# Reordering the lead-in of an audio-tower kernel: TensorE's groups and totals before the state sums, ScalarE's passes spread over more steps

## Chip, cores and metric

One core of a Trainium2 chip. The metric is device time in microseconds, the median of several executions.

## What is computed

Eight batches of 750 x 256 tokens go through three layers, cut here to what matters:

```python
h = relu(layernorm(pairs(x)) @ W.T + b)                  # (8, 375, 256)
u, delta, BC = split(layernorm(h) @ W_in.T)              # u through a 4-tap convolution, delta through softplus
for t in range(375):                                     # 32 states per channel
    s = s * exp(delta[t] * A) + B[t] * u[t]
    y[t] = (s * C[t]).sum(states)
h = h + (y + u * D) @ W_out.T
g = sigmoid(layernorm(h) @ Wg + bg); g = g * (g > 0.5)   # 8 experts
h = h + sum(g[e] * (relu(layernorm(h) @ W1[e] + b1[e]) @ W2[e] + b2[e]) for e in range(8))
```

## The kernel before

Channels or tokens lie on the partitions, one batch is in work at a time, and each batch has a mixer (the states) and 64 expert steps; in the steady part, the mixer of the next batch runs beside the experts of this one. Ahead of that stands the lead-in, steps -6 to 69 of the first batch's mixer, in which the 16 expert weight tensors (8 experts, two each) are also turned into pairs of 16-bit tensors. For each state VectorE multiplies, scans along time and weighs by C (GpSimd weighs every third state), ScalarE makes the decay, and in the lead-in TensorE sums the states into PSUM by an identity matrix. For each weight tensor ScalarE squares (with a sum per partition), TensorE adds that sum over the partitions, ScalarE copies the total out, GpSimd makes the scale of it, ScalarE writes the high part and the scaled copy, GpSimd subtracts in two halves (VectorE does tensors 2 and 8 whole), and the buffer is loaded anew. Each engine runs its own list in order, and the step numbers (`at_tensor`, `at_state`, the `TO_...` offsets) set only the order within an engine's list: engines meet by semaphores, and a wait holds back all that stands behind it.

Of the kernel before, what the change touches and what calls it, by code (L numbers as in the profile page):

```python
# [20 lines left out]
NS = 32  # L21
# [4 lines left out]
E = 8  # L26
# [26 lines left out]
AT_STATE, STATE_STEPS, EARLY = -4, 60, 6  # L53
# [20 lines left out]
BEHIND = set(AT_OUT + AT_T2 + AT_B2) | {AT_GATE, AT_WT}  # L74
assert len({s % 64 for s in AHEAD | BEHIND}) == len(AHEAD) + len(BEHIND)

TO_TOTAL, TO_HIGH, TO_COPY, TO_LOW = 2, 4, 5, (6, 7)
AT_BIAS, AT_HIDDEN = 12, 57


def at_state(n):
    return AT_STATE + (n * STATE_STEPS) // NS


def at_add(n):

    return at_state(n) + (3 if n < 3 else 1 if n >= NS - 3 else 2)
# [24 lines left out]

def at_tensor(t):

    return 0 if t == 1 else 1 + (t - 2) * 50 // (2 * E - 2)


BY_VECTOR = (2, 8)
# [5 lines left out]
    return sum((k in BY_POOL) == pool for k in range(n + 1))  # L124


AT_LOAD = {6: 9, 7: 9, 8: 10, 9: 13, 10: 17, 11: 21, 12: 31, 13: 35, 14: 38, 15: 42}

# [6 lines left out]
def build(nc, x, x_t, tok_w, tok_b, chan, win, wout, bg, w1, w2, b2, out):  # L137
    with ExitStack() as ctx:
# [179 lines left out]
        def wait_weighed(eng, n):  # L318

            if n in BY_POOL:  # L320
                eng.wait_ge(S["pool_weighed"], done_by(n, True))
            else:
                eng.wait_ge(S["weighed"], 2 * done_by(n, False))
# [98 lines left out]
        def _(pe):  # L422
# [123 lines left out]
            def release():  # L546

                while held:
                    out, b, s = held.pop()
                    out(b, s)  # L550

            def chore(b, s):

                if s in BEHIND:
                    release()
                    behind(b, s)
                    if not (isinstance(b, int) and b == 0 and s in (AT_OUT[0], AT_T2[0])):
                        held.append((behind_out, b, s))

            def chore_ahead(b, s):  # L560

                if s in AHEAD:
                    release()
                    ahead(b, s)
                    held.append((ahead_out, b, s))
# [14 lines left out]
            def add_state(n):  # L580

                wait_weighed(pe, n)
                for h in range(DH):
                    last = mm(y_sum[:, h, :], ident[:, :], hs[:, n % SL, h, :], start=(n == 0), stop=(n == NS - 1))  # L584
                last.then_inc(S["y_added"], 1)
# [79 lines left out]
            pe.wait_ge(S["u_padded"], DH)  # L665
            pe.wait_ge(S["dx_ready"], DH)
            for t in range(-EARLY, TURN):
                for n in range(NS):
                    if t == at_add(n):
                        add_state(n)  # L670
                chore(0, t)
                chore_ahead(1, t)
                for n in range(1, 2 * E):
                    if t == at_tensor(n) + TO_TOTAL:
                        total(n)
                if t == 3:
                    pe.wait_ge(S["total_ready"], 2)
                    total_bias()
                if t == 5:
                    pe.wait_ge(S["bias_total"], 1)  # L680
# [12 lines left out]
        def _(act):  # L693
# [193 lines left out]
            def prepare(s):  # L887

                for t in range(1, 2 * E):
                    if t in AT_LOAD and s == AT_LOAD[t]:  # L890
                        load_weights(t)
                    if s == at_tensor(t) and t > 1:
                        square_weights(t)
                    if s == at_tensor(t) + TO_TOTAL:
                        total_out(t)
                    if s == at_tensor(t) + TO_HIGH:
                        weight_high(t)
                    if s == at_tensor(t) + TO_COPY:
                        scale_weights(t)


# [14 lines left out]
            for t in range(-EARLY, TURN):  # L916
                if t == AT_T2[0]:
                    lows_done(act, 2 * E)
                mixer(0, t, True, 0)
                if 64 - EARLY <= t <= 64 + behind_first(-1):  # L920
                    mixer(1, t - 64, True, 1)
                if t == 0:
                    weight_high(0)
                    square_weights(1)
                    scale_weights(0)
                prepare(t)
                if t == 4:
                    act.wait_ge(S["bias_psum"], 1)
                    fn(ssr[:, 2, :], total_b, ACT.Copy, scale=WCAP ** -2,
                       bias=1e-30).then_inc(S["bias_total"], 1)  # L930
# [19 lines left out]
        def _(dve):  # L950
# [246 lines left out]
            def batch(b, par, more, after):  # L1197

                soon = isinstance(b, int) and b == 1
                if after:  # L1200
                    residual(b - 1, 1 - par)
                drive(b, 0, 0)
                for n in range(NS):
                    if n > 0:
                        weigh(b, n - 1, 1)
                    for j in range(NT):
                        if more and n == H_STATS[j] + 1:
                            variance(b + 1, j)
                    if more and n == X_VAR:
                        x_variance(b + 1)  # L1210
                    scan(b, n, 0)
                    drive(b, n, 1)
                    if soon and n == FIRST_ROWS:
                        residual_rows(b - 1, 1 - par)
                    for j in range(NT):
                        if more and n == TOK_SUM[j]:
                            token_sum(b + 1, 1 - par, j)
                        if more and n == H_ROWS[j]:
                            normalise(b + 1, 1 - par, j)
                    weigh(b, n, 0)  # L1220
                    if n == 0:
                        y_begin(b)
                    if after and n == (FIRST_GATE_SUM if soon else GATE_SUM):
                        gate_sum(b - 1)
                    for j in range(NT):
                        if more and n == TOK_SUM[j]:
                            token_relu(b + 1, 1 - par, j)
                        if more and n == H_STATS[j]:
                            stats(b + 1, 1 - par, j)
                    for k in range(RF * NT):  # L1230
                        if more and n == X_HALVES[k]:
                            x_stats(b + 1, k)
                    scan(b, n, 1)
                    for j in range(NT):
                        if more and n == H_STATS[j]:
                            moments(b + 1, j)
                        if more and n == X_HALVES[RF * j + RF - 1]:
                            x_moments(b + 1, j)
                    if after and not soon and n == X2_ROWS:
                        residual_rows(b - 1, 1 - par)  # L1240
                    if after and n == (FIRST_LOW if soon else X2_LOW):
                        rows_low(b - 1, 1 - par)
                    if after and n == (FIRST_GATE_ROWS if soon else GATE_ROWS):
                        gate_rows(b - 1)
                    if n < NS - 1:
                        drive(b, n + 1, 0)
                    for t in BY_VECTOR:
                        if isinstance(b, int) and b == 0 and n == (at_tensor(t) + TO_HIGH - AT_STATE) * NS // STATE_STEPS + 1:
                            weight_low(t)
                weigh(b, NS - 1, 1)  # L1250
                if isinstance(b, int) and b == 0:
                    dve.wait_ge(S["weighed"], 2 * done_by(NS - 1, False))
                    dve.sem_inc(S["weighed"], 2 * len(BY_POOL))
                if more:
                    boundary(b + 1)
# [47 lines left out]
        def _(pool):  # L1303
# [133 lines left out]
            for t in range(-EARLY, TURN):  # L1437
                mixer(0, t, True, 0)
                if 64 - EARLY <= t <= 64 + behind_first(-1):
                    mixer(1, t - 64, True, 1)  # L1440
                if t == 1:
                    for half in range(2):
                        weight_low(0, half)
                for n in range(1, 2 * E):
                    if t == at_tensor(n) + TO_LOW[1]:
                        weight_low(n, 1)
                    if t == at_tensor(n) + TO_TOTAL:
                        weight_scale(n)
                    if t == at_tensor(n) + TO_LOW[0]:
                        weight_low(n, 0)  # L1450
                if t == AT_BIAS:
                    bias_norms()
                if t == AT_HIDDEN:
                    hidden_scales()
                    lows_done(pool, 2 * E)
                    for n in range(2):
                        last = g.memset(hp[n][:, :, T:HW], 0.0)
                    last.then_inc(S["hpad_zeroed"], 1)
# [55 lines left out]
```

## Time and profile before

| what | value |
|---|---|
| median of 3 runs | 1407.61 us (1407.28 to 1408.67) |
| profiled execution's own time | 1409.29 us |
| its span in the trace | 1407.4 us |
| TensorE matmul, share of the span | 1260.6 us, 90% |
| VectorE | 1109.6 us, 79% |
| ScalarE | 1096.8 us, 78% |
| GpSimd | 1076.2 us, 76% |

The shares are means over the whole span; the change acts in about its first 190 us, so the stretches of that part count.

### The profile page before, as it was taken

What the parts mean: (1) busy time and instruction counts of PE and PEld (TensorE: products, weight loads), DVE (VectorE), ACT (ScalarE), POOL (GpSimd) and SP (SyncE); (2) the same over time, 40 slices, a digit from 0 to 9 for tenths busy, and PEclk for the clock granted to TensorE, in tenths of its full rate; (3) what the DMA queues carried; (4) which work ended last, traced back from release to release, by engine and by line L of the source; (5) the groups of instructions that cost most, each with busy time, mean ns of one, the idle gap of its engine ahead of it and who ended that gap; (6) DMA issues with size and microseconds to landing.
All of it is one profiled execution on the core that took longest, in us unless ns stands there. A gap on an engine that the chain in (4) does not pass through costs nothing. (4 is left out here: it accounts for less than half of the span.)

```text
span 1407.4 us, 27487 instructions
## 1 busy us (share of the span) xinstructions
PE 1260.6 (90%) x8572; PEld 906.1 (64%) x8572; DVE 1109.6 (79%) x1975; ACT 1096.8 (78%) x2021; POOL 1076.2 (76%) x1054
## 2 busy tenths in 40 slices
PE   6456566989999999999899998999999999999997
PEld 4234334667767676767677776777676776777775
DVE  3787769999899989997999799998999799920000
ACT  2786856778878888788888887888888888966674
POOL 1365555978788878897899888887888789975554
PEclk8657677999999999999999999999999999999999
DMA  8475523433243424432443244342434244400000
GB/s 262 115 241 146 165 59 93 114 94 99 73 118 94 106 67 116 101 100 59 117 128 89 75 100 119 86 104 68 112 102 99 56 105 109 105 1 12 1 1 12
DMA packets 99000, 134.57 MB, mean 96 GB/s; under 512 B 9700, under 2 KB 96167, under 8 KB 98846
## 3 DMA queue, kind: packets, MB, share of 16 engines
q1 hardware_dynamic: 92286, 122.23, 33.8%
q10 hardware_dynamic: 6560, 10.49, 2.3%
q8 instruction: 72, 1.18, 0.3%
q14 instruction: 82, 0.67, 0.2%
HBM read 128.84 MB, written 3.84 MB: 94 GB/s over the span
## 5 line engine op out<-in xcount | busy, mean ns | idle before, releaser
L611 PE MATMUL O<-w_hi,fa 128*128 128x256 f16 x3072 | 576.7, 273 | 36.0 <-POOL fa L1359 35.2
L1359 POOL TENSOR_TENSOR fa<-fa 128x375 f16<-128x375 f32 x512 | 448.5, 889 | 119.9 <-ACT fa L830 118.6
L1161 DVE TENSOR_TENSOR_SCAN V<-decay,V 128x375 f32<-128x375 f32 x492 | 457.7, 930 | 32.5 <-ACT decay L809 32.0
L828 ACT ACTIVATE fa<-Z,hb_s,zs 128x375 f32<-128x375 f32 x512 | 344.3, 672 | 150.2 <-PE Z L597 149.3
L1347 POOL TENSOR_TENSOR y<-y,hs 128x750 f32<-128x750 f32 x224 | 369.7, 1650 | 86.9 <-DVE hs L1174 86.9
L611 PE MATMUL O<-w_lo,fa 128*128 128x256 f16 x1536 | 418.5, 272 | 0.0
L611 PEld LDWEIGHTS O<-w_hi,fa 128*128 128x128 f16 x3072 | 300.4, 98 | 112.3 <-POOL fa L1359 55.4
L830 ACT ACTIVATE fa<-Z,hb_s,zs 128x375 f16<-128x375 f32 x512 | 345.0, 674 | 2.4 <-PE O L611 2.4
L809 ACT ACTIVATE decay<-dl,chan_s 128x374 f32<-128x374 f32 x512 | 284.0, 614 | 6.8 <-DVE V L1161 6.0
L1150 DVE TENSOR_TENSOR V<-brow,V 128x375 f32<-128x375 f32 x512 | 268.8, 525 | 16.6 <-DMA brow<-bc_kept 16.6
L1174 DVE TENSOR_TENSOR hs<-crow,V 128x375 f32<-128x375 f32 x492 | 262.5, 534 | 2.0 <-DMA crow<-bc_kept 1.5
L597 PE MATMUL Z<-fa,w_hi 128*128 128x375 f16 x1024 | 246.5, 323 | 4.2 <-issue 4.2
L597 PE MATMUL Z<-x2a,w_hi 128*128 128x375 f16 x1024 | 248.7, 325 | 1.1 <-ACT fa L830 0.6
L611 PEld LDWEIGHTS O<-w_lo,fa 128*128 128x128 f16 x1536 | 149.7, 97 | 36.5
L597 PE MATMUL Z<-x2a,w_lo 128*128 128x375 f16 x512 | 166.4, 325 | 0.0
L597 PE MATMUL Z<-fa,w_lo 128*128 128x375 f16 x512 | 165.3, 323 | 0.0
L1370 POOL TENSOR_TENSOR fa<-fa 125x256 f32<-125x256 f32 x192 | 144.4, 780 | 2.3 <-ACT fa L839 2.3
L584 PE MATMUL Z<-hs,ident 128*128 128x375 f32 x128 | 76.4, 740 | 67.7 <-DVE hs L1174 37.1
L597 PEld LDWEIGHTS Z<-fa,w_hi 128*128 128x128 f16 x1024 | 99.5, 98 | 54.4 <-issue 10.3
L597 PEld LDWEIGHTS Z<-x2a,w_hi 128*128 128x128 f16 x1024 | 99.9, 99 | 52.9 <-issue 7.4
L584 PEld LDWEIGHTS Z<-hs,ident 128*128 128x128 f32 x128 | 32.3, 277 | 95.9 <-DVE hs L1174 34.0
L839 ACT ACTIVATE fa<-O,gcur 125x256 f32<-125x256 f32 x192 | 76.9, 482 | 2.7 <-PE O L611 2.7
(172 smaller groups left out, 1034.6 us busy)
## 6 DMA issues: line engine op xcount, KB each, us to landing
brow<-bc_kept SPq DMA_DIRECT2D x256, 187.5 KB, 3.1
crow<-bc_kept SPq DMA_DIRECT2D x256, 187.5 KB, 3.1
x_tok<-in_x SPq DMA_DIRECT2D x42, 125.0 KB
xu<-in_x_t SPq DMA_DIRECT2D x21, 250.0 KB, 3.4
fa<-in_w ACTq DMA_DIRECT2D x4, 1024.0 KB, 5.7
w_hi<-in_w ACTq DMA_DIRECT2D x3, 1024.0 KB, 5.2
w_lo<-in_w ACTq DMA_DIRECT2D x3, 1024.0 KB, 5.6
out<-fa SPq DMA_DIRECT2D x8, 375.0 KB
```

Of the source, the lines that this page charges most:

```text
L584: last = mm(y_sum[:, h, :], ident[:, :], hs[:, n % SL, h, :], start=(n == 0), stop=(n == NS - 1))
L597: last = mm(Z[:, s % ZR, 0:T], w1p[wp][:, e, k, j * 128:(j + 1) * 128], x2[par][xp][:, k, :], start=(n == 1), stop=(n == 3 * DH))
L611: last = mm(O[:, b, cols], hp[hq][:, s % HR, t * P:t * P + 128], w2p[wp][:, e, j, :], start=(j == 0 and n == 0 and t != 1), stop=(j == HJ ...
L809: fn(decay[:, n % DR, h, 1:T], dl[:, h, 1:T], ACT.Exp, scale=a_s[:, h, n:n + 1]).then_inc(S["decay_ready"], 1)
L828: fn(h32[:, s % HR, :], Z[:, s % ZR, 0:T], ACT.Relu, **args)
L830: fn(hp[0][:, s % HR, 0:T], Z[:, s % ZR, 0:T], ACT.Relu, **args).then_inc(S["relu_done"], 1)
L1150: v.tensor_tensor(drv[:, h, :], brow[:, n % 2, :], u[:, h, :], ALU.mult).then_inc(S["driven"], 1)
L1161: v.tensor_tensor_scan(kept, decay[:, n % DR, h, :], drv[:, h, :], 0.0, ALU.mult, ALU.add).then_inc(S["scan_done"], 1)
L1174: v.tensor_tensor(hs[:, n % SL, h, :], crow[:, n % 2, :], drv[:, h, :], ALU.mult).then_inc(S["weighed"], 1)
L1347: g.tensor_tensor(y[:, :, :], y[:, :, :], hs[:, n % SL, :, :], ALU.add).then_inc(S["y_added"], 1)
L1359: g.tensor_tensor(hp[1][:, s % HR, 0:T], h32[:, s % HR, :], hp[0][:, s % HR, 0:T], ALU.subtract).then_inc(S["lo_done"], 1)
L1370: g.tensor_tensor(acc[:, t, :], acc[:, t, :], tmp[:, t, :], ALU.add).then_inc(S["acc_done"], 1)
```

## The change

The state sums of TensorE come one step later (but for the last three) and stand behind the next batch's groups and the weight totals in each step. For a weight tensor, the steps from the square to the total's copy, the high part, the scaled copy and the lower halves grow from 2, 4, 5, 6 and 7 to 4, 7, 8, 9 and 10 (tensors 12 to 15: 3, 5, 6, 7 and 8). The squares of tensors 2 to 11 come up to three steps earlier, those of 12 to 15 at steps of their own; the loads, and the total of the bias, move by up to five steps.

```diff
--- before.py
+++ after.py
@@ -74,7 +74,8 @@
 BEHIND = set(AT_OUT + AT_T2 + AT_B2) | {AT_GATE, AT_WT}
 assert len({s % 64 for s in AHEAD | BEHIND}) == len(AHEAD) + len(BEHIND)
 
-TO_TOTAL, TO_HIGH, TO_COPY, TO_LOW = 2, 4, 5, (6, 7)
+TO_TOTAL, TO_OUT, TO_HIGH, TO_COPY, TO_LOW = 2, (4, 3), (7, 5), (8, 6), ((9, 7), (10, 8))
+CLOSE = 12
 AT_BIAS, AT_HIDDEN = 12, 57
 
 
@@ -112,7 +113,12 @@
 
 def at_tensor(t):
 
-    return 0 if t == 1 else 1 + (t - 2) * 50 // (2 * E - 2)
+    return (34, 38, 43, 46)[t - CLOSE] if t >= CLOSE else 0 if t == 1 else 1 + (t - 2) * 46 // (2 * E - 2)
+
+
+def place_of(t, offsets):
+
+    return at_tensor(t) + offsets[t >= CLOSE]
 
 
 BY_VECTOR = (2, 8)
@@ -124,7 +130,7 @@
     return sum((k in BY_POOL) == pool for k in range(n + 1))
 
 
-AT_LOAD = {6: 9, 7: 9, 8: 10, 9: 13, 10: 17, 11: 21, 12: 31, 13: 35, 14: 38, 15: 42}
+AT_LOAD = {6: 4, 7: 11, 8: 12, 9: 15, 10: 18, 11: 21, 12: 30, 13: 35, 14: 38, 15: 41}
 
 
 
@@ -665,15 +671,15 @@
             pe.wait_ge(S["u_padded"], DH)
             pe.wait_ge(S["dx_ready"], DH)
             for t in range(-EARLY, TURN):
-                for n in range(NS):
-                    if t == at_add(n):
-                        add_state(n)
-                chore(0, t)
                 chore_ahead(1, t)
                 for n in range(1, 2 * E):
                     if t == at_tensor(n) + TO_TOTAL:
                         total(n)
-                if t == 3:
+                for n in range(NS):
+                    if t == at_add(n) + (n < NS - 3):
+                        add_state(n)
+                chore(0, t)
+                if t == 4:
                     pe.wait_ge(S["total_ready"], 2)
                     total_bias()
                 if t == 5:
@@ -891,11 +897,11 @@
                         load_weights(t)
                     if s == at_tensor(t) and t > 1:
                         square_weights(t)
-                    if s == at_tensor(t) + TO_TOTAL:
+                    if s == place_of(t, TO_OUT):
                         total_out(t)
-                    if s == at_tensor(t) + TO_HIGH:
+                    if s == place_of(t, TO_HIGH):
                         weight_high(t)
-                    if s == at_tensor(t) + TO_COPY:
+                    if s == place_of(t, TO_COPY):
                         scale_weights(t)
 
 
@@ -924,7 +930,7 @@
                     square_weights(1)
                     scale_weights(0)
                 prepare(t)
-                if t == 4:
+                if t == 5:
                     act.wait_ge(S["bias_psum"], 1)
                     fn(ssr[:, 2, :], total_b, ACT.Copy, scale=WCAP ** -2,
                        bias=1e-30).then_inc(S["bias_total"], 1)
@@ -1245,7 +1251,7 @@
                     if n < NS - 1:
                         drive(b, n + 1, 0)
                     for t in BY_VECTOR:
-                        if isinstance(b, int) and b == 0 and n == (at_tensor(t) + TO_HIGH - AT_STATE) * NS // STATE_STEPS + 1:
+                        if isinstance(b, int) and b == 0 and n == (place_of(t, TO_HIGH) - AT_STATE) * NS // STATE_STEPS + 1:
                             weight_low(t)
                 weigh(b, NS - 1, 1)
                 if isinstance(b, int) and b == 0:
@@ -1442,11 +1448,11 @@
                     for half in range(2):
                         weight_low(0, half)
                 for n in range(1, 2 * E):
-                    if t == at_tensor(n) + TO_LOW[1]:
+                    if t == place_of(n, TO_LOW[1]):
                         weight_low(n, 1)
-                    if t == at_tensor(n) + TO_TOTAL:
+                    if t == place_of(n, TO_OUT):
                         weight_scale(n)
-                    if t == at_tensor(n) + TO_LOW[0]:
+                    if t == place_of(n, TO_LOW[0]):
                         weight_low(n, 0)
                 if t == AT_BIAS:
                     bias_norms()
```

## Rows read from the trace of the kernel before

**Rows 1.** Windows: stretch, length, busy PE, PEld, DVE, ACT, POOL (instructions), clock, DMA, GB/s.

```profile
38.00:70.00 32.00, 15.27 (x32) 7.48 (x32) 25.03 (x44) 23.97 (x34) 11.04 (x8) 0.67 0.47 117
70.00:100.00 30.00, 16.62 (x29) 8.94 (x30) 24.93 (x43) 25.79 (x31) 19.67 (x12) 0.50 0.78 230
100.00:130.00 30.00, 18.54 (x48) 11.06 (x47) 24.83 (x43) 25.16 (x31) 19.42 (x14) 0.73 0.55 164
130.00:160.00 30.00, 16.94 (x38) 10.26 (x38) 19.89 (x38) 22.23 (x28) 14.30 (x11) 0.67 0.60 176
```

**Rows 2.** Waits, 38 to 215 us: waiter, releaser: total us, times, longest.

```profile
ACT ssr L863 <- PE O L573: 12.1, 7, 2.9
...
ACT h L702 <- PE C L435: 5.1, 3, 2.9
...
ACT w_hi L870 <- POOL s_w L1385: 3.4, 3, 1.8
```

**Rows 3.** Groups of instructions, 38 to 192 us: GpSimd's lower halves, mean in ns.

```profile
L1397 POOL TENSOR_TENSOR w_lo<-fa,w_hi 128x1024 f16<-128x1024 f32 x10 | 21.2, 2129 | 6.3 <-ACT fa L878 6.3
```

## Prediction

> The change acts only on the lead-in, in which the first batch's 32 states are scanned while ScalarE prepares sixteen weight tensors; the batches behind it keep their order. From 38 to 160 us, 122 us, ScalarE is busy for 97.2 us and VectorE for 94.7 us, so ScalarE is the fuller engine but stands idle for 24.8 us, and neither is at its floor [rows 1].
>
> No work is removed: the same passes, totals and additions run. What moves is who waits. ScalarE runs in order, so a total that has not come holds back the decays behind it and, through them, the scans. It waits 12.1 us for totals, which TensorE has queued behind state sums, 5.1 us for token products of the next batch, queued likewise, and 3.4 us for the scale from GpSimd [rows 2]. With these groups in front and ScalarE's passes two to three steps further back, most of these 20.6 us of waiting can go. Not all of it comes out at the end: VectorE must also close its own 27.3 us of idle time, its additions come a step later, and only the stretch before the last states counts, since the last tensor ends at the same steps as before. I take about half, 10 us, and as the experts start once the lead-in ends, it passes to the end almost whole: 1407.6 - 10 = 1398 us.
>
> The strongest way to the other side: the lower halves now run one step before ScalarE issues the reload of the same buffer, for seven tensors, where it was two or three, so a late GpSimd would block ScalarE at the issue; a half of 2.13 us at each of seven reloads [rows 3] is 15 us, which less 12 us won gives 1411 us.
>
> I forecast 1398 us, between 1388 and 1408 us; faster 0.75, within 0.2% 0.13, slower 0.12.

## The result and the profile after

The changed kernel takes 1391.03 us (median; 1390.24 to 1392.07) against 1407.55 us before (now the median of four runs): a ratio of 0.9879, with a 95% interval of 0.9864 to 0.9895, or 16.5 us less. The forecast of faster, 1398 us within 1388 to 1408 us, holds, but the gain was put at 10 us.

The windows of the changed kernel, with the columns and stretches of [rows 1]:

```profile
38.00:70.00 32.00, 17.27 (x35) 9.46 (x36) 26.90 (x48) 24.91 (x32) 8.91 (x7) 0.59 0.57 156
70.00:100.00 30.00, 20.67 (x36) 9.87 (x36) 26.82 (x44) 26.89 (x33) 25.25 (x16) 0.56 0.70 212
100.00:130.00 30.00, 20.94 (x60) 13.34 (x59) 28.29 (x47) 28.66 (x37) 20.27 (x14) 0.80 0.63 195
130.00:160.00 30.00, 18.78 (x42) 10.05 (x42) 24.01 (x44) 27.45 (x32) 22.62 (x16) 0.72 0.65 197
```

In the same 122 us, ScalarE is now busy for 107.9 us instead of 97.2 and VectorE for 106.0 instead of 94.7. The work is the same, so it is done sooner. Between the same events, from just ahead of the first decay to the last scaled copy, the two kernels show (before first, the changed kernel second; same columns):

```profile
39.00:199.00 160.00, 92.91 (x206) 50.80 (x206) 119.01 (x202) 126.58 (x156) 86.06 (x58) 0.67 0.55 154
```

```profile
37.70:181.00 143.30, 92.95 (x206) 51.16 (x206) 119.44 (x202) 125.29 (x155) 87.10 (x58) 0.69 0.59 172
```

ScalarE's busy time is 126.6 and 125.3 us, its idle time 33.4 and 18.0 us. VectorE's idle time falls from 41.0 to 23.9 us. The stretch is 16.7 us shorter; ScalarE's idle time gives 15.4 us of that, and its busy time, at 155 instead of 156 instructions, the other 1.3 us.

ScalarE's waits in that stretch of the changed kernel, those of 0.5 us and more (waiter, releaser: total, times, longest):

```profile
ACT decay L815 <- DVE V L1167: 4.3, 2, 2.2
ACT decay L815 <- POOL w_lo L1403: 3.6, 2, 2.0
ACT xT L735 <- PE C L458: 2.2, 2, 1.5
ACT up L728 <- PE C L458: 1.7, 1, 1.7
ACT w_lo L884 <- POOL w_lo L1403: 1.5, 1, 1.5
ACT ssr L869 <- POOL w_lo L1403: 1.2, 1, 1.2
ACT ssr L935 <- PE O L584: 1.1, 1, 1.1
ACT w_hi L876 <- POOL s_w L1391: 1.1, 2, 0.6
ACT h L708 <- PE C L441: 0.5, 1, 0.5
ACT decay L815 <- DVE dl L1070: 0.5, 1, 0.5
...
```

Against [rows 2]: the 12.1 us at weight totals are gone from the list (what is left is 1.1 us at the bias total), the token products hold ScalarE for 0.5 us instead of 5.1, the scale from GpSimd for 1.1 instead of 3.4. New are 6.3 us (3.6 + 1.5 + 1.2) behind GpSimd's lower halves, where ScalarE issues a reload and the old contents are still being read. The halves of the group in [rows 3] take as long as there (2127 instead of 2129 ns; another group of ten went from 2128 to 2337 ns):

```profile
L1403 POOL TENSOR_TENSOR w_lo<-fa,w_hi 128x1024 f16<-128x1024 f32 x9 | 19.1, 2127 | 2.4 <-ACT fa L884 2.4
```

### The profile page after: what moved, and what is told of

Read it like the earlier page. It is cut to its first block and busy times, and to the rows that moved or that the text cites. A ratio compares the mean times of both kernels' runs of the same rounds, so it can differ in the third digit from the quotient of the medians.

```text
span 1388.4 us, 27487 instructions
## 1 busy us (share of the span) xinstructions
PE 1261.6 (91%) x8572; PEld 906.9 (65%) x8572; DVE 1108.4 (80%) x1975; ACT 1095.4 (79%) x2021; POOL 1077.3 (78%) x1054
## 5 line engine op out<-in xcount | busy, mean ns | idle before, releaser
L1156 DVE TENSOR_TENSOR V<-brow,V 128x375 f32<-128x375 f32 x512 | 269.3, 526 | 17.1 <-DMA brow<-bc_kept 17.1
L617 PEld LDWEIGHTS O<-w_lo,fa 128*128 128x128 f16 x1536 | 150.0, 98 | 37.1 <-issue 0.2
```

Of the source, the lines that this page charges most:

```text
L617: last = mm(O[:, b, cols], hp[hq][:, s % HR, t * P:t * P + 128], w2p[wp][:, e, j, :], start=(j == 0 and n == 0 and t != 1), stop=(j == HJ ...
L1156: v.tensor_tensor(drv[:, h, :], brow[:, n % 2, :], u[:, h, :], ALU.mult).then_inc(S["driven"], 1)
```

## What held the kernel before

The prediction showed ScalarE's waits and not what TensorE did meanwhile. These are, between the events named above, TensorE's waits at the state sums (line 584 before, 590 after), the waits of ScalarE at groups of the next batch that the prediction left out, and VectorE's waits at the scans (waiter, releaser: total, times, longest), first before, then with the change:

```profile
PE Z L584 <- DVE hs L1174: 37.1, 14, 10.3
PE Z L584 <- POOL hs L1328: 25.4, 8, 8.0
...
ACT up L722 <- PE C L452: 3.8, 1, 3.8
ACT xT L707 <- PE C L445: 3.6, 2, 2.6
...
ACT xT L729 <- PE C L452: 0.9, 1, 0.9
...
DVE hs L1161 <- issue: 11.4, 4, 4.2
DVE V L1161 <- ACT decay L809: 7.2, 5, 3.5
```

```profile
PE Z L590 <- DVE hs L1180: 24.7, 9, 11.7
PE Z L590 <- POOL hs L1334: 10.0, 6, 4.2
...
DVE V L1167 <- ACT decay L815: 8.3, 6, 3.1
DVE hs L1167 <- issue: 2.0, 1, 2.0
```

The timeline of the kernel before, in steps 31 to 33 of the lead-in (start us, duration, engine, line, operation, tiles; in brackets the idle time before it and its releaser):

```profile
130.41 2.00 ACT L878 ACTIVATE w_lo<-w_lo,s_w 128x2048 f32<-128x2048 f32 x1
...
132.19 2.87 PE L584 MATMUL Z<-hs,ident 128*128 128x375 f32 x4 [4.80 <-DVE hs L1174]
...
134.86 0.43 PE L573 MATMUL O<-ssq,fa 128*128 128x1 f32 x2
...
135.14 3.24 PE L435 MATMUL C<-tokw_s,xu 128*125 128x256 f32 x8
...
135.32 0.17 ACT L863 ACTIVATE ssr<-O 128x1 f32<-128x1 f32 x1 [2.90 <-PE O L573]
...
138.43 0.47 ACT L702 ACTIVATE h<-C,xrs 125x256 f32<-125x256 f32 x1 [2.94 <-PE C L435]
138.80 1.09 ACT L809 ACTIVATE decay<-dl,chan_s 128x374 f32<-128x374 f32 x2
...
139.48 0.93 DVE L1161 TENSOR_TENSOR_SCAN hs<-decay,V 128x375 f32<-128x375 f32 x1 [3.81 <-issue]
...
143.96 1.09 ACT L809 ACTIVATE decay<-dl,chan_s 128x374 f32<-128x374 f32 x2
...
144.66 0.94 DVE L1161 TENSOR_TENSOR_SCAN V<-decay,V 128x375 f32<-128x375 f32 x1 [1.53 <-ACT decay L809]
```

TensorE stands idle for 4.80 us until VectorE has weighed a state, adds it, and only then does the total and the token product queued behind it. ScalarE, done at 132.4, waits 2.90 us for that total, then 2.94 us for the product, which itself takes 3.24 us, and its next two decays come at 138.80. VectorE's scan stands for 3.81 us. The profile names no releaser for it, but it is the scan of state 20 and the decay at 138.80 is the decay of that state: the scan starts 0.68 us after it, as the scan at 144.66 starts 0.70 us after its own decay, to which the profile does put the wait. The sum that its state buffer needs, that of state 16, was done by then, as TensorE added state 18 at 132.19. The end by the state's own decay holds for the other three scans without a named releaser too (decays at 154.16, 169.24 and 186.42, scans at 154.85, 169.93 and 187.10), so all 11.4 us are waits for late decays. One stop of TensorE thus stops ScalarE, and through it VectorE, which brings the next state late.

## Experiments

Each ratio is to the kernel before as measured beside the run: there it took 1411.6 us for the first four runs and 1411.3 us for the last two, against 1407.6 us beside the changed kernel. So times of different runs are compared by their ratios. The expectations are in times on the scale of 1407.6 us. The start of the chip's work differs between profiles (the first decay begins between 37.8 and 41.3 us), so for each kernel the lead-in is also given from the first decay to the copy of the first batch's output projection: 170.8 us before (39.10 to 209.94), 154.6 us with the change (37.82 to 192.39).

### TensorE's new order alone

The kernel before, with this one edit:

```diff
-                for n in range(NS):
-                    if t == at_add(n):
-                        add_state(n)
-                chore(0, t)
                 chore_ahead(1, t)
                 for n in range(1, 2 * E):
                     if t == at_tensor(n) + TO_TOTAL:
                         total(n)
+                for n in range(NS):
+                    if t == at_add(n) + (n < NS - 3):
+                        add_state(n)
+                chore(0, t)
```

> The kernel before with TensorE's new order alone (the next batch's groups and the weight totals in front of the state sums, these a step later); ScalarE's and GpSimd's steps, the loads and the bias as before. Theory: before the change ScalarE lost its time behind TensorE's state sums, 12.1 us at totals and 13.4 us at groups of the next batch (5.1 + 3.6 + 3.8 + 0.9), and either half of the change lifts much of that, so about 1397 us, with ScalarE's wait for totals under 5 us. Rival 1, the distance between ScalarE's passes is what counts: 1403 us or more, the wait for totals still near 12 us, since a total asked for two steps behind its square meets GpSimd's and VectorE's lag in any order. Rival 2, the order is what counts: 1391 to 1393 us.

Measured: 1397.2 us, a ratio of 0.9900 (0.9880 to 0.9919); the lead-in takes 157.5 us. Its ScalarE waits:

```profile
ACT w_hi L870 <- POOL s_w L1385: 9.9, 5, 3.5
ACT decay L809 <- DVE V L1161: 3.2, 2, 2.2
ACT up L722 <- PE C L452: 2.8, 1, 2.8
ACT w_hi L858 <- issue: 2.1, 1, 2.1
ACT xT L707 <- PE C L445: 2.0, 2, 1.5
...
```

No total holds ScalarE any more, and all its waits for TensorE fall from 25.5 to 4.8 us. In their place it waits 9.9 us for GpSimd's scale: the high part that uses it follows the total's copy by only two steps here, by three with the change. Rival 1 is out. The theory's 1397 us would be a ratio of 0.9925, just outside the interval; rival 2's 1391 to 1393 us, 0.9882 to 0.9896, lie inside it. The next run takes the theory's other half away.

### The greater distance alone

The changed kernel with the edit above turned back; steps, loads and bias as in the change.

> The changed kernel with TensorE's old order (state sums at their old step and first, then the groups, then the totals); all else of the change stays, the greater distance between ScalarE's passes, the loads and the bias. Theory: the totals now have two more steps to come, so ScalarE's wait for them goes nearly to zero, but the groups of the next batch still stand behind state sums: about 1397 us, with some 10 us of waits of ScalarE for the groups left. Rival 1, distance is what counts: 1391 to 1393 us. Rival 2, order is what counts: 1403 us or more.

Measured: a ratio of 0.9994 (0.9977 to 1.001), no gain; lead-in 170.7 us. Its ScalarE waits:

```profile
ACT h L708 <- PE C L441: 10.8, 3, 6.2
ACT decay L815 <- POOL w_lo L1403: 7.6, 2, 5.4
ACT xT L713 <- PE C L451: 5.6, 2, 3.8
ACT decay L815 <- DVE V L1167: 3.5, 2, 2.2
ACT xT L735 <- PE C L458: 2.6, 1, 2.6
ACT up L728 <- PE C L458: 2.4, 1, 2.4
ACT ssr L869 <- PE O L579: 1.6, 1, 1.6
...
```

As expected the wait for totals falls, from 12.1 to 1.6 us. But the waits for groups of the next batch grow from 13.4 to 21.4 us, so ScalarE still waits 23.0 us for TensorE: most of the wait moved to the next thing that stands behind the same stop. Another 7.6 us are new, at decays behind a reload that waits for GpSimd's lower halves, which the kernel before does not have; the run can't tell the two apart, but in the whole change, with 6.3 us of the same waits, the gain is there. The theory that either half lifts much of it has fallen; the order counts.

### State sums at their old steps, but behind groups and totals

The changed kernel with the step more taken back:

```diff
-                    if t == at_add(n) + (n < NS - 3):
+                    if t == at_add(n):
```

> The changed kernel with the state sums at their old steps, still behind the groups and totals of each step. Theory: what counts is who stands in front within a step, so the step more is worth little: 1391 us, within 2 us. Rival: the step more is the part that counts, as a sum of a state that VectorE or GpSimd has not weighed holds back all groups and totals of the next steps: 1396 us or more, with ScalarE waiting for TensorE again.

Measured: a ratio of 0.9935 (0.9918 to 0.9952); lead-in 162.0 us. The totals no longer hold ScalarE, the groups do, for 15.5 us (10.1 us at token products). The rival holds: the step more is worth about as much as the place within the step. Both are the same thing, the sum set further back in TensorE's list.

### Totals alone in front

The kernel before with the loop over `total(n)` moved ahead of the loop over `add_state(n)`, and nothing else.

> The kernel before with the weight totals alone moved in front of the state sums of the same step; the groups of the next batch stay behind them, sums at their old steps, no other change. Theory: ScalarE's 12.1 us of waiting for totals fall to 5 us or less and about 6 us come out at the end, 1401 us; the groups' waits stay. Rival 1 (distance counts): 1406 to 1409 us, the total's wait only moves to another place. Rival 2 (the order as a whole counts): close to the time of the kernel with the order alone.

Measured: a ratio of 0.9988 (0.9976 to 1.0), lead-in 168.5 us. ScalarE's wait for totals falls to 7.9 us, for groups it rises to 15.9 us (7.8 + 4.2 + 3.9): 23.8 us together. The theory's 1401 us, a ratio of 0.9953, has fallen. Rival 1's 1406 to 1409 us fit, but its reason, the distance, was tested by the run above and gave nothing; rival 2, a time close to that of the new order alone, is out. A total in front of the sum of its own step still has the sums of all earlier steps ahead of it.

### State sums another step later

The changed kernel with

```diff
-                    if t == at_add(n) + (n < NS - 3):
+                    if t == at_add(n) + (n < NS - 3) + (n < NS - 4):
```

> The changed kernel with the state sums of states 0 to 27 a further step later in TensorE's list (two steps instead of one; state 28 keeps one, the last three none). Theory now: what cost the time before was TensorE standing at the sum of a state not yet weighed, with groups and totals behind it; the changed kernel has only 5.7 us of ScalarE's waits for TensorE left up to 181 us, so at most 4 us more come, a ratio to the kernel before of 0.985 to 0.988. Rival 1, the gain is proportional to the lag of the sums (about 8 us for each place further back so far): 0.982 or less. Rival 2, the buffers of the states come free too late (four slots), VectorE's scans wait for sums: 0.990 or more, with more than the 2.0 us of VectorE's unexplained waits at the scans into the state buffers.

Measured: a ratio of 0.9885 (0.9852 to 0.9919); lead-in 158.0 us. No further gain, so a gain in proportion to the lag is excluded. ScalarE's waits for TensorE (4.5 + 2.1 + 1.4 = 8.0 us) do not fall below those of the changed kernel, and its waits behind GpSimd's lower halves are 11.0 us. VectorE's waits without a named releaser at scans are 1.1 us, and they too end with a decay; no wait of VectorE's is put down to a sum of TensorE's, so the state buffers do not run out either.

### Later loads

The changed kernel with four loads a step later:

```diff
-AT_LOAD = {6: 4, 7: 11, 8: 12, 9: 15, 10: 18, 11: 21, 12: 30, 13: 35, 14: 38, 15: 41}
+AT_LOAD = {6: 5, 7: 12, 8: 12, 9: 16, 10: 18, 11: 21, 12: 31, 13: 35, 14: 38, 15: 41}
```

> The changed kernel with the loads of weight tensors 6, 7, 9 and 12 issued one step later, those at which ScalarE stood blocked for 6.3 us in all (1.2, 1.5, 1.6 and 2.0 us) until GpSimd had done the lower halves. Theory: ScalarE's waits in the lead-in come out at the end nearly whole, so 4 to 6 us less than the changed kernel, a ratio to the kernel before of 0.984 to 0.985. Rival: the blocked time only takes the place of waits that VectorE's scans have anyway (rows of B and C that arrive late, 9.8 us), so the ratio stays within 0.001 of 0.988.

Measured: a ratio of 0.9874, with a wide interval of 0.9828 to 0.9919; lead-in 156.6 us. Inconclusive: the profile still has ScalarE waiting 9.0 us behind lower halves, three times, up to 5.7 us. The edit did not take the wait away (ScalarE's waits in all are 20.1 us, with the change 17.9), so it can't tell what that wait costs at the end.

## Why the direction was right and the gain larger than forecast

**The main cause: TensorE no longer stops at a state that has not been weighed while work that ScalarE waits for is queued behind it.** Before, TensorE's list put the sum of a state in front of the weight totals (the sum over the partitions that the scale of a weight tensor needs) and of the next batch's groups (its token products, transposes and projections). From the first decay to the last scaled copy it idled 62.5 us ahead of these sums (37.1 us for VectorE, 25.4 us for GpSimd), and ScalarE in turn idled 25.5 us for what stood behind them: 12.1 us for totals, 13.4 us for groups. With the change TensorE still idles 34.7 us ahead of the sums, but ScalarE only 5.7 us for TensorE. The lead-in, from the first decay to the copy of the first batch's output projection, is 16.3 us shorter (170.8 to 154.6 us), and the median of the whole kernel 16.5 us. (The spans of the two profiled executions differ by 19.0 us: 1.3 ahead of the first decay, 16.3 in the lead-in, 1.5 behind it.)

The runs, sorted by time, show that it is the order. The waits and the lead-in are from one profile each (the 0.7 and 1.1 us at totals are those at the bias total):

| kernel | ScalarE waits for TensorE, us | of these at totals | ScalarE's waits in all, us | lead-in, us | ratio of times to the kernel before (95%) |
|---|---|---|---|---|---|
| before | 25.5 | 12.1 | 33.2 | 170.8 | 1 |
| greater distance between ScalarE's passes alone, old order | 23.0 | 1.6 | 34.6 | 170.7 | 0.9994 (0.9977 to 1.001) |
| totals alone in front of the sums | 23.8 | 7.9 | 31.5 | 168.5 | 0.9988 (0.9976 to 1.0) |
| whole change, sums not a step later | 16.2 | 0.7 | 25.1 | 162.0 | 0.9935 (0.9918 to 0.9952) |
| new order alone, old distance | 4.8 | 0 | 20.5 | 157.5 | 0.9900 (0.9880 to 0.9919) |
| whole change | 5.7 | 1.1 | 17.9 | 154.6 | 0.9879 (0.9864 to 0.9895) |

The time follows ScalarE's waits in all and not the wait for totals: with that one nearly gone and the order as before, the kernel is as slow as before. The lead-in less these waits is 136.1 to 137.6 us in every row, as ScalarE makes the same passes in all of them; so a wait that goes is worth what it takes off the sum of the waits, net of those that come in its place.

**Step by step.**

- *ScalarE's waits hold back the decays and so the scans.* Right, and more so than the prediction knew. ScalarE's idle time fell by 15.4 us and the stretch from the first decay to the last scaled copy by 16.7 us, at nearly the same busy time (126.6 and 125.3 us). VectorE's scans stood 18.6 us for late decays before and 10.3 us with the change.
- *20.6 us of waits can go* (12.1 at totals, 5.1 at token products, 3.4 at GpSimd's scale). Too small: 8.3 us more at the transposes and projections of the next batch (3.6 + 3.8 + 0.9) hung on the same order and were left out. Of these 28.9 us, 5.7 us remain.
- *About half comes out at the end*, 10 us. This is the term that was mis-sized. Of the waits above 23.2 us went, 7.8 us of other waits came, 6.3 of them at reloads, and the net 15.4 us of ScalarE's idle time came out whole. The reason given for the discount was that VectorE has idle time of its own to close. But much of that idle time was not its own: of its 41.0 us before, 18.6 us were scans that waited for late decays (7.2 us that the profile puts down to decays, and 11.4 us without a named releaser, in all four cases ended by the state's own decay) and 5.0 us a late high part, all of ScalarE's making. With the change these are 10.3 us (8.3 + 2.0) and 0, which is 13.3 of the 17.1 us by which VectorE's idle time fell.
- *TensorE's sums come a step later*, told as something that works against the gain. Wrong in sign: with that step alone taken back, the ratio is 0.9935, so it is worth about half the gain.
- *ScalarE's passes further apart* were counted as a source of gain beside the order. Alone they give nothing measurable (0.9994): the wait for totals falls by 10.5 us, but 8.0 us come at groups and 7.6 us at reloads. What they may add to the order lies between 0.9900 and 0.9879, with intervals that overlap, so it is not resolved. In the traces they trade 9.9 us of waiting for GpSimd's scale for 1.1 us there and 6.3 us behind lower halves.
- *The way to the other side*, ScalarE blocked at reloads until GpSimd is done: it exists, at 6.3 us against the 15 us of the bound. Moving four loads a step later did not remove the waits (9.0 us), so what they cost at the end is not measured.

The gain does not go on: with most sums one step further back still, the ratio was 0.9885 (0.9852 to 0.9919), since ScalarE hardly waits for TensorE any more (8.0 us, and 11.0 us at reloads).

## What to carry to other kernels

An engine that runs its list in order passes its waits on to whatever is queued behind them: when an engine waits, look at what the *releaser* had been waiting for, and move the item that waits for the slowest producer behind those that are ready and wanted elsewhere. Giving the consumer more time for one of the things behind the stop moved most of the wait here to the next of them, so add up all of its waits before and after. Here the idle time of VectorE was in large part ScalarE's, passed on by late decays; such time should be counted once, and not discounted from the gain. Where the profile names no releaser of a wait, compare its end with the end of each thing that the instruction needs.

## What the runs showed of the hardware

A short operation of VectorE can take several times as long beside GpSimd. In the changed kernel the sum of the token bias and the relu behind it ran while GpSimd did lower halves:

```profile
106.33 1.33 DVE L991 TENSOR_TENSOR h<-h,tokb_r 125x256 f32<-125x256 f32 x1
107.59 0.53 DVE L1180 TENSOR_TENSOR hs<-crow,V 128x375 f32<-128x375 f32 x1
108.05 1.76 DVE L996 TENSOR_SCALAR h<-h 125x256 f32<-125x256 f32 x1
...
116.67 0.41 DVE L991 TENSOR_TENSOR h<-h,tokb_r 125x256 f32<-125x256 f32 x1
117.12 0.29 DVE L996 TENSOR_SCALAR h<-h 125x256 f32<-125x256 f32 x1
```

```profile
105.26 4.40 POOL L1403 TENSOR_TENSOR w_lo<-w_hi 128x1024 f16<-128x1024 f32 x2
```

The first pair took 1.33 and 1.76 us, the second, with GpSimd idle, 0.41 and 0.29 us; the slow relu ended at 109.81, just after GpSimd's pair of halves at 109.66. The weighing between them, which reads one input from PSUM (`V`), took its usual 0.53 us. The Trainium skill, "SBUF — State Buffer", section "SBUF: two separate sides", says that VectorE and GpSimd share a pair of ports which is held for a whole instruction while the other blocks, for VectorE's operations with two inputs in SBUF or in a two-port mode; the trace agrees in these operations. The two slow ones cost 2.4 us of VectorE's time, little beside the 16.5 us here.
